# Attention over graph edges: masks and masked scores two groups ahead, and two of four maxima before the weighing

**Profiler page.** How to read it: one execution, slowest core, us unless ns; L and a number is a source line. 1 busy time by engine, 2 the same in 40 slices (tenths; PEclk the granted TensorE clock), 3 DMA queues, 4 the chain that set the end, 5 groups by cost and what they waited for, 6 DMA issues and landing times. The chain is left out here.

```text
span 8230.7 us, 105418 instructions
## 1 busy us (share of the span) xinstructions
PE 5545.6 (67%) x23182; PEld 3817.8 (46%) x23182; DVE 5758.4 (70%) x15019; ACT 3357.1 (41%) x10639; POOL 6035.6 (73%) x6415
## 2 busy tenths in 40 slices
PE   7779756766666666777666666666665555777784
PEld 4445424433444444444444444444445444566673
DVE  8998668888666666666666665555544444699997
ACT  3334357777355543333333332000001111566666
POOL 5777767777777767777677776777777777777774
PEclk9999988888888889999899998777765555799987
DMA  2112154444222225444444444544433332222221
GB/s 85 59 61 69 60 136 118 121 121 108 74 64 63 63 66 145 119 119 119 124 132 119 119 118 137 120 116 116 116 95 62 62 62 60 52 55 54 53 52 40
DMA packets 631757, 747.76 MB, mean 91 GB/s; under 512 B 256916, under 2 KB 490024, under 8 KB 631000
## 3 DMA queue, kind: packets, MB, share of 16 engines
q0 software_dynamic: 239264, 571.34, 25.8%
q1 hardware_dynamic: 391592, 169.55, 8.4%
q10 hardware_dynamic: 272, 0.14, 0.0%
HBM read 615.74 MB, written 124.77 MB: 90 GB/s over the span
## 5 line engine op out<-in xcount | busy, mean ns | idle before, releaser
L964 DVE TENSOR_TENSOR acc<-acc,ps 128x256 f32 (+3 forms) x4662 | 1745.5, 374 | 1541.0 <-PE ps L2016 1241.7
L1295 POOL DMA_INDIRECT rows<-table_gcn,index_dst x1976 | 1881.5, 952 | 668.9 <-issue 568.8
L2016 PE MATMUL ps<-rows,hot 128*128 128x256 f32 (+2 forms) x5516 | 1522.9, 413 | 1213.0 <-DMA rows<-table_gcn,index_dst 463.2
L2016 PEld LDWEIGHTS ps<-rows,hot 128*128 128x128 f32 x5516 | 1112.3, 249 | 1618.3 <-issue 709.7
L1906 ACT ACTIVATE ut<-u,fld 128x128 f16<-128x128 f16 x1568 | 541.7, 392 | 1525.7 <-DVE u L1954 1524.7
L1295 POOL DMA_INDIRECT rows<-table_gat,index_dst x830 | 783.9, 945 | 290.0 <-issue 256.9
L1295 POOL DMA_INDIRECT rows<-table_mean,index_src x782 | 739.4, 946 | 249.6 <-issue 228.1
L1295 POOL DMA_INDIRECT rows<-table_lin,index_dst x782 | 738.2, 944 | 247.2 <-issue 236.2
L1257 PE MATMUL ps<-prod,hot 128*128 128x257 f32 x1564 | 601.1, 503 | 350.4 <-DVE acc L964 181.3
L1998 PE MATMUL ps<-prod,ut 128*128 128x392 f16 x3136 | 739.5, 364 | 1.9 <-ACT ut L1906 1.9
L1295 POOL DMA_INDIRECT hot_v<-table_gcn,index_dst x576 | 548.5, 952 | 175.4 <-issue 163.0
(11 more groups left out here) (450 smaller groups left out, 10831.6 us busy)
## 6 DMA issues: line engine op xcount, KB each, us to landing
fld<-dst_rows SPq DMA_DIRECT2D x98, 544.0 KB, 4.3
rows<-table_gcn,index_dst POOLq DMA_INDIRECT x1976
table_gcn<-acc SPq DMA_DIRECT2D x147, 128.0 KB
fld<-left_rows SPq DMA_DIRECT2D x147, 128.0 KB
pay<-dst_rows SPq DMA_DIRECT2D x832, 1.0 KB
rows<-table_gat,index_dst POOLq DMA_INDIRECT x830
rows<-table_lin,index_dst POOLq DMA_INDIRECT x782
rows<-table_mean,index_src POOLq DMA_INDIRECT x782
```

The costliest lines, as they stand in the source:

```text
L964: c.nc.vector.tensor_tensor(to, to, product, ALU.add).then_inc(c.added.sem, 1)
L1295: pool.indirect_dma_start(to(q, j), None, table, bass.IndirectOffsetOnAxis(ap=c.idx[k][:, t:t + 1], axis=0)).then_inc(c.gathered[q % per]. ...
L2016: product_ = pe.matmul(c.ps[:, bank(q, j), 0:used], c.hot[:, r % 2, j, :], row_of(c, s, r, j, used), start=t <= SUMMED, stop=t < SUMMED or ...
```

**Timings so far.**

| what | value |
|---|---|
| time, median of 3 runs | 8239.66 us (8228.31 to 8246.11) |
| the profiled execution: time, span | 8233.67 us, 8230.7 us |
| busy: PE, DVE, ACT, POOL | 5545.6, 5758.4, 3357.1, 6035.6 us |
| 7400 to 7600 us: PE, DVE, ACT, POOL busy | 150.96, 185.62, 140.57, 148.79 us |
| 7400 to 7600 us: TensorE clock granted | 1.00 |

**Computes.**

```python
e = leaky_relu(a_src[src] + a_dst[dst], 0.2)        # 2 heads
m = segment_max(e, dst)
ee = exp(e - m[dst])
denom = segment_sum(ee, dst)
alpha = ee / (denom[dst] + 1e-16)
out = segment_sum(xs[src] * alpha[:, :, None], dst)  # 2 heads x 64
```

**Change tried.** ScalarE takes the mask out of the masked scores as a step of its own, two groups ahead and first in the loop; the masked scores of two groups ahead follow the exponentials and the turned one-hots, all four parts in one piece; the factor of the next group comes behind them, except near the end, where it stands before them. VectorE makes the one-hots three groups ahead, and takes the second of the next group's four maxima in front of the weighing rather than behind it. In front of the loop, the mask and the masked scores of group 1 and the one-hots of group 2 are added.

```diff
@@ ScalarE @@
+            def mask(i, r):
+                q = RING * i + r
+                act.wait_ge(c.hot_ready.sem, q + (c.hot_ready.n + 1))
+                if q:
+                    act.wait_ge(m.scaled.sem, q * 4 + m.scaled.n)
+                nc.scalar.activation(s.mask8[:, :, :], hot_of(r), ACT.Copy, scale=-1.0,
+                                     bias=1.0).then_inc(m.masked.sem, 1)
+
             def masked(i, r, b):
 
                 q = RING * i + r
                 if b == 0:
-                    act.wait_ge(c.hot_ready.sem, q + (c.hot_ready.n + 1))
-
-                    nc.scalar.activation(s.mask8[:, :, :], hot_of(r), ACT.Copy, scale=-1.0,
-                                         bias=1.0).then_inc(m.masked.sem, 1)
                     act.wait_ge(m.masked.sem, q + (m.masked.n + 1))
...
             def body(i, r):
                 q = RING * i + r
-                if nxt(i, r):
-                    for b in range(3):
-                        masked(*nxt(i, r), b)
+                if nxt(i, r, 2):
+                    mask(*nxt(i, r, 2))
                 act.wait_ge(m.scored.sem, q + (m.scored.n + 1))
                 nc.scalar.activation(weight8, s.z[:, :, :], ACT.Exp).then_inc(m.powered.sem, 1)
                 nc.scalar.activation(heads(s.wt)[:, :, :, CH], s.z[:, :, :], ACT.Exp).then_inc(m.kept.sem, 1)
                 if nxt(i, r):
-                    masked(*nxt(i, r), 3)
-
                     turned(*nxt(i, r))
+                    if q + 2 >= AG - 2:
+                        factor(*nxt(i, r))
+                if nxt(i, r, 2):
+                    for b in range(4):
+                        masked(*nxt(i, r, 2), b)
+                if q + 2 < AG - 2:
                     factor(*nxt(i, r))
...
+            mask(0, 0)
             for b in range(4):
                 masked(0, 0, b)
             turned(0, 0)
             factor(0, 0)
+            mask(0, 1)
+            for b in range(4):
+                masked(0, 1, b)
             written_out(AG, body, RING)
@@ VectorE, weigh(i, r) @@
                 if nxt(i, r):
 
                     chunk_max(*nxt(i, r), 0)
+                    chunk_max(*nxt(i, r), 1)
                 dve.wait_ge(m.powered.sem, q + (m.powered.n + 1))
@@ VectorE, body(i, r) @@
                 q = RING * i + r
-                if nxt(i, r, 2):
-                    hot(*nxt(i, r, 2))
+                if nxt(i, r, 3):
+                    hot(*nxt(i, r, 3))
                 weigh(i, r)
                 if nxt(i, r):
-                    chunk_max(*nxt(i, r), 1)
                     chunk_max(*nxt(i, r), 2)
                     chunk_max(*nxt(i, r), 3)
@@ VectorE, in front of the loop @@
             hot(0, 1)
+            hot(0, 2)
             written_out(AG, body, RING)
```

**Outcome.** New time over old: 0.996, so close to no change.

The changed kernel takes 8214.6 us (median of 6 runs, 8199.0 to 8218.11) against 8245.44 us for the kernel before on the same chip: a ratio of 0.996 with a 95% interval of 0.995 to 0.9971. The forecast was 8206 us in a range of 8191 to 8226 us.

What follows compares the result with a forecast made beforehand. VectorE was taken to bound the attention stage; closing its two waits would give 43 us, the gathers' floor alone 21 us; with the ring's slack about 34 us was taken, giving 8206 us, range 8191 to 8226 us.

Steps and rivals of the forecast that it cites:

- VectorE's idle time: Attention stage, VectorE about 10.26 us a group: the change removes no work, so only idle time can be won.
- The two waits: VectorE's idle waits in every attention group, before the weighing and the last maximum: 0.41 us a group, 43 us over 104.
- Masked scores two groups ahead: ScalarE's scores made earlier, with a 0.68 us maximum in the first gap, should close both VectorE waits, 0.41 us a group.
- the last maximum's wait: VectorE waits for TensorE's fourth transpose, which waits for masked scores and a free bank: 20.9 us in 78 groups.
- the wait for the exponentials: VectorE's weighing waits for ScalarE's edge exponentials, which come behind masked scores: 11.2 us in 78 groups.
- GpSimd's gathers as the next limit: Attention stage: gathers need 10.06 us a group against VectorE's 9.85, so that floor alone leaves 0.20 us a group, 21 us.
- the ring of four groups: In the attention stage it lets VectorE run ahead of the gathers' floor for part of the stage; no separate size given.

**Why the prediction was right, and where its reasons were off.**

The time came out as forecast: 8214.6 us against 8206 us, and a saving of 30.8 us where 34 us were expected. The main cause is that VectorE, which set the pace of the attention loop, lost two waits in every group: the loop went from 1065.3 to 1031.7 us. What did it is one instruction's place. With only the second of the four maxima moved in front of the weighing, and all else as before, the kernel took 8197.8 us against 8232.84 us on the same chip, 0.9958 of its old time; the whole change took 0.996. From there on GpSimd's gathers, at 9.99 us a group, and TensorE's falling clock set the pace.

Point by point:

- **VectorE's idle time is what can be won: right.** An undisturbed group went from 10.20 us (median) to 9.57 us, with the same instructions on VectorE.
- **The two waits, counted as 0.41 us a group from the profile's idle time: too small.** Closing them was worth up to 0.63 us (9.57 us is the group shown; 9.60 us is the median with wide look-ups and one gather of eight left out). An instruction that waits starts after the one in front of it has ended, while one that does not wait starts within its last tenth of a microsecond (two maxima of 0.68 us take 1.28 us together). The idle time that the profile prints leaves this out.
- **Masked scores two groups ahead, as what closes both waits: not needed.** For the last maximum's wait the prediction named masked scores and a free bank. Only the bank held it: the fourth transpose needed the bank that the second maximum reads, and the masked scores were ready 0.54 us or more earlier in every group. Moving that maximum freed the bank, and covered the wait for the exponentials. Masks and masked scores two groups ahead, without the move, took 0.9997 of the old time. They did close the wait for the exponentials, but not the other, and the falls of TensorE's clock took the gain: with TensorE's look-up of node scores made 48 columns wide instead of four, which kept the mean clock at 0.99 rather than 0.86, the same version took 0.9969.
- **GpSimd's gathers as the next limit: right, and only half of it.** The estimate of 10.06 us a group was close to the 9.99 us measured and to the loop's 10.02 us. The slack that the ring of four groups was to give helped little, at best: with masked scores two groups ahead ScalarE needs the rows so early that it mostly (91 of 104 groups) starts them about 1.7 us behind the end of the group's last issue, which is when they have just landed.
- **TensorE's clock: missing.** The new order brought 61 falls to the lower level in 900 us, where there had been 17. The transposes then take about 1.7 times as long and VectorE waits for them. This limit lies beside that of the gathers: with wide look-ups alone the ratio was 0.9961, with one gather in eight left out alone 0.9948, with both 0.9926. Against 10.02 us a group, both together freed 0.27 us (9.75 us), the wide look-ups alone nothing (10.03 us) and the gather alone 0.08 us (9.94 us).

So that the sum came out so close was luck, two errors that cancel: 0.63 us were to be had rather than 0.41 us, and two limits, of which one was foreseen, kept about half of it.

Open: why the clock falls in most groups with the new order and hardly did with the old, which ran the same narrow look-ups. Without either limit the loop takes 9.75 us a group on average with a median of 9.60 us, since 39 of 103 groups are longer, mostly by 0.1 to 0.4 us; the kernel before has the same spread (10.34 and 10.20 us). In three of these long groups the trace shows VectorE pausing once, for 0.2 to 0.3 us, while it adds up the sums; what it waits for there is open.

**What to carry to other kernels.**

When an in-order engine waits twice in a loop, look for an instruction that it could run in the first wait and that also releases what the second one waits for; moving one line did here what a deeper pipeline did not. Looking further ahead on one engine moves its needs nearer to whoever feeds it, so work out the feeder's pace first. When a limit is taken away and nothing happens, take the next one away together with it before calling the first harmless.

**What the runs showed of the hardware.**

TensorE's granted clock fell from 2.4 to 1.2 GHz while TensorE was busy for all of the 3.40 us shown ahead of the fall, with matmuls of four columns among its work. With the same matmuls 48 columns wide the mean clock of the changed kernel's loop went from 0.87 to 0.97, and to 0.99 with one of eight gathers left out; with the second maximum alone it went from 0.85 to 0.98, with masks ahead alone from 0.86 to 0.99. The Trainium skill, page "TensorE: Matmul & The Clock Gate", section "HAM oscillation — how this bites in real kernels", puts such falls down to gaps in which TensorE is idle. The traces here do not agree with that as the only cause: there was no gap ahead of the fall shown, and filling the gaps with idle matmuls left 32 of 61 falls in place (mean clock 0.94). They agree with it for most falls of the kernel before: ahead of 11 of 17 TensorE was idle for over half of the stretch. What the chip measures is not shown by these runs.

In the changed kernel's group, consecutive VectorE instructions overlap by 0.08 us where the second waits for nothing: two maxima of 0.68 us in 1.28 us. The Trainium skill, page "VectorE: DVE Perf Modes", section "The DRAIN you can't avoid", says that the next operation starts only when the pipe is empty, and that one that isn't held starts earlier; the trace agrees with the second half.
